# A router fused with part of the shared expert, and a new order of score tiles, in a macaron block

### What is the reference?

```python
def ffn(x):                       # 16384 tokens, H = 256, I = 512, E = 32
    shared = swiglu(x, shared_gate_w, shared_up_w, shared_down_w)
    logits = x @ gate_w                                # one expert per token
    ids, top = argmax(logits), max(logits)
    xs = (x * sigmoid(top)[:, None])[argsort(ids)]
    routed = swiglu_per_expert(xs, routed_*_w)         # ragged, sorted by expert
    return shared + routed[inverse order]

x = x + 0.5 * ffn(layernorm(x))
x = x + attention(layernorm(x))   # 16 heads of 16, |i - j| <= 128; returns its input plus the output
x = x + 0.5 * ffn(layernorm(x))
```

### What was edited?

`router` becomes `lead_ffn`: it computes the shared expert of the first `lead` chunks (16 of 32 in the first feed-forward, 8 in the second) and, between the slices of each, routes 2 or 4 chunks, one of them the next one that it computes. The weights are split there once and kept. `shared_ffn` with the scatter does the remaining 16 chunks of the first feed-forward and 13 of the second; the stage with the gather does 11 and adds the routed rows of the 21 others, on VectorE, where GpSimd added before. The scatter takes the places without a copy, in groups of 8 tiles not bound to chunks. In attention the tiles of scores for the maxima go in the order 0, 3, 1, 2 and each step takes half of a tile's pieces (1 of 2, or 2 of 4) at either of its two places.

```diff
+            return (i, m) if exists(i, m) else None
+        def routed_at(i, m):
+            at = (i, m - 1) if m else (i - 1, 3)
+            return at if exists(*at) else None
+        def scaled_at(i, m):
+            at = (i, m + 1) if m < 3 else (i + 1, 0)
+            return at if exists(*at) else None
+        def normed_at(i, m):
+            at = (i, m + 2) if m < 2 else (i + 1, m - 2)
+            return at if exists(*at) else None
...
+            for i in range(4):
+                body(i, i % 2, i // 2)
+            with eng.Fori(2, lead // 2 - 1) as i:
+                for v in range(2):
+                    body(2 * i + v, v, i)
+            for v in range(2):
+                body(lead - 2 + v, v, lead // 2 - 1)
...
+                def body(i, v, w):
+                    for k in range(per):
+                        if exists(i, k):
+                            pass_on(i, k)
+                        if k == 1:
+                            if positive(i):
+                                store(i - 1, 1 - v)
+                                if exists(i, 1):
+                                    load_added(i + 1, 1 - v)
+                            if fill:
+                                clear(i)
...
+                def root(i, k):
+                    u = side(i, k)
+                    pool.wait_ge(vare_ok, seq(i, k) + 1)
+                    pool.tensor_tensor(rstd[u][:], vare[u][:], neg_half[:], ALU.pow).then_inc(rstd_ok, 1)
+                def high(i, c, v):
+                    pool.wait_ge(xT_ok, seq(i, 1) + 1)
+                    if positive(c - 1):
+                        pool.wait_ge(gu_ps, KI * c - KI)
+                    hold(pool, pool_passed)
+                    pool.tensor_scalar(xT_hi[v][:], xT[side(i, 1)][:], 1.0, 0.0, ALU.mult, ALU.add).then_inc(hi_ok, 1)
+                def body(i, v, w):
+                    for m in range(KI):
+                        if m == 2 and exists(i, 1):
+                            high(i, i + 1, 1 - v)
+                        at = normed_at(i, m)
+                        if at:
...
+                def copy_turned(i, k):
+                    act.wait_ge(t_ok, seq(i, k) + 1)
+                    former = away(i, k, -2)
+                    if former:
+                        act.wait_ge(lg_ps, seq(i, k) - 1)
+                        if former[1] == 1:
+                            act.wait_ge(lo_ok, former[0] + 2)
+                    for n in range(KD):
+                        last = act.copy(xT[side(i, k)][:, n, :], psT[n][:])
+                    last.then_inc(xT_ok, 1)
...
+                def low(i, c, v):
+                    dve.wait_ge(hi_ok, c + 1)
+                    if positive(c - 1):
+                        dve.wait_ge(gu_ps, KI * c - KI)
+                    dve.tensor_tensor(xT_lo[v][:], xT[side(i, 1)][:], xT_hi[v][:].bitcast(F32), ALU.subtract).then_inc(lo_ok, 1)
...
+                    for m in range(KI):
+                        dve.wait_ge(act_ok, KI * i + m + 1)
+                        dve.wait_ge(gu_ps, KI * i + m + 1)
+                        if positive(KI * i + m - 1):
+                            dve.wait_ge(hlo_ok, KI * i + m - 1)
+                        dve.tensor_tensor(h[m % 2][:], act_g[m % 2][:], psU[m % 2][:], ALU.mult).then_inc(h_ok, 1)
+                        dve.wait_ge(hhi_ok, KI * i + m + 1)
+                        dve.tensor_tensor(h_lo[v][:, m, :], h[m % 2][:], h_hi[v][:, m, :].bitcast(F32),
+                                          ALU.subtract).then_inc(hlo_ok, 1)
+                        if m == 0 and positive(i):
+                            for j in range(J):
+                                add(i - 1, j, 1 - v, w if v else w - 1)
+                        if m == 2 and exists(i, 1):
+                            low(i, i + 1, 1 - v)
+                        for at, task in ((scaled_at(i, m), scale), (routed_at(i, m), route), (normed_at(i, m), norm)):
+                            if at:
+                                task(*at)
                 dve.wait_ge(consts, 2)
...
+                        former = {0: routed(i - 1, 0), 1: routed(i - 1, 1)}
+                    else:
+                        former = {0: routed(i - 1, 1), 1: routed(i - 1, 2)}
+                    pe.wait_ge(lo_ok, i + 1)
+                    for m in range(KI):
+                        if positive(KI * i + m - 1):
+                            pe.wait_ge(h_ok, KI * i + m - 1)
+                        ms = slice(m * P, (m + 1) * P)
+                        for n, dst, done in ((0, psG[m % 2], g_ps), (1, psU[m % 2], gu_ps)):
+                            g = 0
+                            for k in range(KD):
+                                for a, t in ((sw_hi, xT_hi), (sw_hi, xT_lo), (sw_lo, xT_hi)):
+                                    last = pe.matmul(dst[:], a[n][:, k, ms], t[v][:, k, :], start=(g == 0),
+                                                     stop=(g == 3 * KD - 1))
+                                    g += 1
+                            last.then_inc(done, 1)
+                        if m == 0 and positive(i):
+                            down(i - 1, 1 - v, former)
+                            former = {0: (y_ok, J * i - 1), 1: (y_ok, J * i)}
+                        at = routed_at(i, m)
+                        if at:
+                            logits(*at, former[lg_bank(*at)])
+                            former[lg_bank(*at)] = routed(*at)
+                        at = turned_at(i, m)
+                        if at:
+                            turn(*at)
+                    return former
+                turn(-1, 1)
                 pe.wait_ge(gw_in, 16)
...
+                def load_source(g):
+                    if g > 1:
+                        sp.wait_ge(scaled_ok, g - 1)
+                    sp.dma_start(source[g % 2][:], chunk(view(xn_d, GT), g)).then_inc(source_in[g % 2], 16)
+                def load_other(n):
+                    if n >= RING:
+                        sp.wait_ge(other_ok, n - RING + 1)
+                    sp.dma_start(other_y[n % RING][:], chunk(view(gather[0]), OTHERS[n])).then_inc(other_y_in[n % RING], 16)
...
+                def scale_rows(g):
+                    u, i = g % 2, g // 2
+                    pool.wait_ge(source_in[u], 16 * i + 16)
+                    if i:
+                        pool.wait_ge(sent[u], 16 * GT * i)
+                    pool.tensor_tensor(scaled[u][:], source[u][:],
+                                       scatter[1][:, g * GT:(g + 1) * GT].unsqueeze(2).broadcast_to([P, GT, D]),
+                                       ALU.mult).then_inc(scaled_ok, 1)
+                def send(g):
+                    pool.wait_ge(scaled_ok, g + 1)
+                    for j in range(GT):
                         pool.indirect_dma_start(
-                            out=scatter[0], out_offset=bass.IndirectOffsetOnAxis(ap=place_c[u][:, j:j + 1], axis=0),
-                            in_=moved[u][:, j, :], in_offset=None).then_inc(rows_moved[u], 16)
-                def scale_tokens(c, u, i):
...
+                def fetch(into, c, landed):
+                    for j in range(J):
+                        pool.indirect_dma_start(
+                            out=into[:, j, :], out_offset=None, in_=gather[1],
+                            in_offset=bass.IndirectOffsetOnAxis(ap=place[:, c * J + j:c * J + j + 1], axis=0)
+                        ).then_inc(landed, 16)
...
+                def fetch_other(n):
+                    u = n % RING
+                    if n >= RING:
+                        pool.wait_ge(other_out[u], 16 * (n // RING))
+                    fetch(other[u], OTHERS[n], other_in[u])
...
+                def add_other(n):
+                    u, i = n % RING, n // RING
+                    dve.wait_ge(other_y_in[u], 16 * i + 16)
+                    dve.wait_ge(other_in[u], 16 * J * i + 16 * J)
+                    dve.tensor_tensor(other[u][:], other[u][:], other_y[u][:], ALU.add).then_inc(other_ok, 1)
...
                         if m == 0 and positive(c):
                             for j in range(J):
                                 add(c - 1, j, 1 - u, i - 1 + u)
-                        if m == KI - 2 and not last:
+                        if m == 1 and gather:
+                            for n in others_at(c):
+                                add_other(n)
+                        if m == KI - 2 and not is_last(c):
...
         USES, USE_AT, PER_QUAD = [2, 4, 4, 2], [0, 2, 6, 10], 12
+        S_TILE, S_AT = [0, 3, 1, 2], [0, 4, 8, 2]
+        HALVES = {2: ((0,), (1,)), 4: ((0, 1), (2, 3))}
...
-                            uses = range(USES[t]) if within(b_) else range(0)
-                            maxima(b_, g_, t, uses[0:2])
+                            uses = HALVES[USES[S_TILE[t]]] if within(b_) else ((), ())
+                            maxima(b_, g_, S_TILE[t], uses[0])
                             jobs_at(st - 1, "b")
```

(115 more changed lines are left out.)

550 lines of the change are left out of this document (287 added, 263 removed).

### What does the profiler show before the change?

One profiled execution on the slowest core, in us unless ns is written; L12 is line 12 of the kernel. 1 busy time (PEld: TensorE's weight loads), 2 busy tenths in 40 slices (PEclk: granted clock), 3 DMA queues, 4 the chain that ended last, 5 costly groups with the idle time before them and its releaser, 6 DMA issues. The chain is left out here.

```text
span 5189.3 us, 103116 instructions
## 1 busy us (share of the span) xinstructions
PE 4637.7 (89%) x28124; PEld 3739.2 (72%) x28125; DVE 2908.8 (56%) x8494; ACT 1952.5 (38%) x4001; POOL 2334.5 (45%) x2285
## 2 busy tenths in 40 slices
PE   8599997999995999998999899989588799999788
PEld 8488886888884666666666666669477688888676
DVE  7755453333335777777777777768655233333444
ACT  1133332333332555555555555532122233333222
POOL 1133333455553554454455445421355355553653
PEclk9799998999997999999999999985799899999899
DMA  8744443333333554554455455436354334332653
GB/s 264 234 132 143 144 146 116 125 122 120 130 108 102 147 144 140 140 146 135 141 142 146 134 143 146 141 112 197 128 172 158 117 113 137 116 125 86 189 160 119
DMA packets 536612, 734.53 MB, mean 142 GB/s; under 512 B 44032, under 2 KB 395264, under 8 KB 536320
## 3 DMA queue, kind: packets, MB, share of 16 engines
q1 hardware_dynamic: 484096, 563.02, 35.5%
q0 software_dynamic: 52224, 167.82, 10.2%
HBM read 438.63 MB, written 289.93 MB: 140 GB/s over the span
## 5 line engine op out<-in xcount | busy, mean ns | idle before, releaser
L1680 DVE CUSTOM_DVE_ANT_0 at_masked<-at_psS,at_beyond 128x384 f32<-128x384 f32 (+1 forms) x2048 | 893.1, 486 | 411.5 <-PE at_psS L1801 405.7
L1561 ACT ACTIVATE at_probT<-at_psT 128x384 f32<-128x384 f32 x1024 | 449.4, 489 | 364.5 <-PE at_psT L1819 363.6
L1801 PE MATMUL at_psS<-at_k_st,at_q_st 96*128 96x384 f32 (+1 forms) x2048 | 564.2, 328 | 16.5 <-DVE at_nmax L1680 12.7
L1801 PEld LDWEIGHTS at_psS<-at_k_st,at_q_st 96*128 96x128 f32 x2048 | 383.0, 195 | 142.7 <-DVE at_nmax L1680 111.0
L1488 POOL TENSOR_SCALAR_AFFINE_SELECT at_probT<-at_probT 128x512 f32<-128x512 f32 x384 | 246.3, 642 | 498.6 <-ACT at_probT L1561 477.0
L1558 ACT ACTIVATE at_probT<-at_psT 128x512 f32<-128x512 f32 x512 | 278.1, 595 | 406.8 <-PE at_psT L1816 406.8
L1819 PE MATMUL at_psT<-at_q_st,at_k_st 98*128 98x384 f32 x1024 | 375.7, 388 | 58.0 <-issue 42.4
L1831 PE MATMUL at_psC<-at_probT,at_v_col 128*32 128x256 f32 (+1 forms) x4096 | 395.7, 451 | 4.0 <-issue 3.4
L1492 POOL TENSOR_SCALAR_AFFINE_SELECT at_probT<-at_probT 128x512 f32<-128x512 f32 x384 | 244.3, 636 | 236.8 <-ACT at_probT L1558 236.4
L1819 PEld LDWEIGHTS at_psT<-at_q_st,at_k_st 98*128 98x128 f32 x1024 | 198.9, 205 | 152.0 <-ACT at_probT L1561 81.1
L1003 DVE TENSOR_TENSOR f2e_h<-f2e_act_g,f2e_psU 128x512 f32<-128x512 f32 x148 | 101.7, 687 | 248.8 <-PE f2e_psU L1051 248.8
(11 more groups left out here) (384 smaller groups left out, 14068.1 us busy)
## 6 DMA issues: line engine op xcount, KB each, us to landing
stack_d<-at_pr_hi SPq DMA_DIRECT2D x128, 512.0 KB, 2.8
at_k_st<-stack_d SPq DMA_DIRECT2D x128, 384.0 KB, 4.9
at_q_st<-stack_d SPq DMA_DIRECT2D x256, 192.0 KB, 5.5
stack_d<-at_pr_lo SPq DMA_DIRECT2D x128, 256.0 KB, 3.2
grouped_d<-zeros SPq DMA_DIRECT2D x20, 1024.0 KB, 7.5
f2e_x<-grouped_d SPq DMA_DIRECT2D x148, 128.0 KB, 2.1
routed_d<-f2e_o SPq DMA_DIRECT2D x148, 128.0 KB, 1.7
f1e_x<-grouped_d SPq DMA_DIRECT2D x144, 128.0 KB, 2.1
```

The lines of the kernel that those rows point to most:

```text
L1561: act.activation(probT[t][:, i, :], bank[:, 0:3 * P], ACT.Exp).then_inc(ex_ok, 1)
L1680: last = dve.tensor_tensor_reduce(masked[(USE_AT[t] + i) % S_BANKS][:, n * 2 * P:n * 2 * P + w].rearrange("p (a c) -> p a c", c=P), psS[(U ...
L1801: last = pe.matmul(psS[(USE_AT[t] + i) % S_BANKS][:, n * 2 * P:n * 2 * P + w], q_st[g][0:ROWS, head, t * P:(t + 1) * P], k_st[g][0:ROWS, h ...
```

### How fast was the old version?

| what | before |
|---|---|
| time, median of 3 runs | 5191.82 us (5186.88 to 5194.12) |
| the profiled execution: time, span | 5190.84 us, 5189.3 us |
| PE (TensorE) busy | 4637.7 us, 89% |
| DVE (VectorE) busy | 2908.8 us, 56% |
| ACT (ScalarE) busy | 1952.5 us, 38% |
| POOL (GpSimd) busy | 2334.5 us, 45% |
| granted TensorE clock, mean | 0.94 |

### What happened to the run time?

The edit saved 2.4% of the run time.

The changed kernel takes 5068.68 us (median of 4 runs, 5054.89 to 5075.68) beside 5190.4 us for the kernel before on the same chip: ratio 0.9762, 95% interval 0.974 to 0.9784. Its profiled execution spans 5067.2 us at a mean granted clock of 0.951.

A forecast was written before the change was run, and what follows sets the result against it. The prediction took TensorE to bound the kernel where nothing interrupts it, with slower stages around. Gains of 28 us (first feed-forward), 75 (second) and 25 (attention) sum to 128, giving 5062 us, range 4970 to 5130.

The forecast's parts named there:

- GpSimd stretches VectorE: Second feed-forward's shared stages: GpSimd's work stretches h_lo to 1459 ns instead of 879; its sums move to VectorE.
- Chunks in the shared stages: Shared stages after: 16 chunks with the whole scatter 355 us; second feed-forward 13 x 22.5 + 12 and 11 x 22.5 + 20.
- The fused groups: Fused stages: 25 us a group with two routed chunks (16 x 25 = 400), 36 with four (8 x 36 + 15 = 303).
- The sums before the change: Stages before: first feed-forward 195 + 588 = 783 us, its router priced as the second; second 195 + 380 + 376 = 951.
- The fusion as a source of gain: Both feed-forwards: router laid under shared chunks, counted within gains of 28 us in the first and 75 us in the second.
- Attention: Attention keeps PE busy 60.1 of 65 us; an even number of pieces per step should return about 25 us.
- The serial rival: Fused groups made serial by VectorE's in-order queue: 36 and 55 us, 330 us more, about 5390 us; chance of slower 0.05.

### Why was the prediction right, and where its parts were not?

The total was forecast at 5062 us and measured at 5068.7, a gain of 122 us where 128 had been summed. The main cause of the measured gain is that GpSimd's tensor instructions hold up VectorE's h_lo (the low part of the product h, which the down product needs) far less in the shared stages of the second feed-forward. That feed-forward gave 92 of the 122 us; attention gave 14 and the first feed-forward 17. Its gather stage is free of the meetings (h_lo 1459 to 699 ns on average), its scatter stage in part (1266 to 997 ns, TensorE's waits for the y sums behind h_lo 31.6 to 8.0 us). A smaller part, 12 us with the fusion undone, comes from the starts of these stages, which no longer load and split the weights. That the total came within 7 us is partly luck: its parts were off by up to 75 us, and the errors cancelled.

**GpSimd stretches VectorE: right, and larger than priced.** Before, the scaling of the scattered tokens (3.6 us) met the first h_lo of most chunks, and the sums of the gathered rows (4.6 us) met others; h_lo took up to 4.2 us and 4.8 us instead of 0.69, and TensorE waited. The 879 ns that the forecast took as the undisturbed mean were stretched too: with no meetings it is 692. With one wait added to the kernel before, which only shifts the scaling, that scatter stage fell from 363.4 to 318.8 us; with one wait added to the changed kernel, which brings the meeting back, its first scatter stage rose from 313.0 to 371.4 us. With the sums put back on GpSimd, in the kernel with the fusion undone, the gather stage rose from 314.5 to 391.1 us. The Trainium skill, page "SBUF — State Buffer", section "SBUF: two separate sides", says that VectorE and GpSimd share a pair of ports under an exclusive lock, which a VectorE operation with two SBUF inputs and a GpSimd operation that reads SBUF cannot hold at once. The traces agree: an h_lo that starts 0.66 us into a scaling ends 0.55 us after it, while h, which reads one operand from PSUM, keeps its 687 ns (in the changed kernel's second scatter stage nine h ran wholly inside a GpSimd tensor instruction, and none took more than 691 ns).

**Chunks in the shared stages: 22.2 to 22.5 us were taken, too slow.** The forecast carried over the pace of the scatter stage before. From first product to last y that was 21.3 us a chunk (340.3 over 16), and 18.4 when the one added wait kept the scaling off the first h_lo, so the pace of before was the meeting and not the work. After the change the first scatter stage took 18.6 us a chunk (297.6 over 16), the second 19.3 (250.9 over 13) and the gather stage 20.1 (221.6 over 11). The second scatter stage gave some of it back: its chunks were done at 4037 us, but GpSimd's scatter ran to 4065, and TensorE stood idle 33.7 us until the experts began.

**The fused groups: 25 us with two routed chunks was too fast, 36 us with four was right.** A fused group is one shared chunk with the routing of two or four chunks between its slices. The first fused stage took 475.1 us where 400 had been put, 29.7 us a group. The trace has TensorE busy 24.0 us a group (383.3 over 16), so it was the waits that had been left out: 92 us in which it stood idle, 37.0 of them for y sums and 27.2 for h_lo, which here take their usual 0.69 us but stand in VectorE's queue behind the norm, scaling and routing. That the queue's order makes these waits is read from the trace, not tested. The second fused stage took 299.6 where 303 had been put.

**The sums before the change were off too.** The forecast took them from windows that are not the stages: the 195 us put for a router begin 45 us inside attention, where the second router took 180.5. It priced the first feed-forward's two stages at 783 us (they took 805.2) and put 755 for after (788.1, the fused stage 75 over and the scatter stage 42 under): 17 us gained, 28 forecast. It priced the second's three at 951 (920.2) and put 876 for after (828.0): 92 gained, 75 forecast.

**The fusion as a source of gain: right in the first feed-forward only, and hidden in the total.** The forecast put the router "under shared chunks" and counted that as gain. With the fusion alone undone, the first feed-forward without its experts takes 862.5 us instead of 832.4, so there the fusion saves 30 us; in the second it saves nothing (871.8 and 872.3). Yet with the fusion undone the whole kernel is faster, 5030.2 us, ratio 0.9702 against 0.9762, because attention takes 1788.0 us instead of 1851.8. Most of those 64 us are not the fusion's work but the position of attention's code behind it: with the fusion kept and that code moved by 139 instructions, attention is 59 us shorter (the 10.5 us of the added instructions taken off), the ratio is 0.9673, and its interval overlaps that of the kernel without the fusion.

**Attention: 25 us forecast, 13.6 measured, by two larger parts.** The forecast expected the even number of pieces in a step to return idle time of TensorE. The even order of score tiles is worth 54 us (with the old order put back, attention takes 1906.0 us instead of 1851.8): weight loads of scores waited 111.4 us for the maxima and then 13.5. Against that stand 41 us by which attention got longer in the changed kernel with the old order (1865.4 to 1906.0). The forecast had no term for it. In the changed kernel the code of TensorE's loop is loaded again in each of 13 passes, and TensorE stops in each for up to 4.2 us and then up to 3.0 us, 75 us in all, with the granted clock at 0.90 to 0.95 in most of the windows where it stops. With the loop moved by 139 instructions the loads and these stops cease in the loop, attention takes 1803.3 us, and the kernel 5021.2 us. The kernel before loaded as much code (131 packets in attention, 132 after) but had one such stop in a pass (42.4 us). That the second stop makes the 41 us fits these numbers (29.3 us with the old order) and was not tested by itself. The Trainium skill, page "Runtime: NRT & Kernel Launch", section "Instruction fetch mechanics", describes a store of 128 KiB for TensorE, 2048 instructions, refilled in blocks of 16 KiB, and a stop where the target of a taken branch lies outside a window of two blocks. The packets of 16 KB and the stops agree. The window of two blocks does not: with the loop moved, no packet is loaded in its passes, though a pass has 1626 instructions in the trace and two blocks hold 512 by the page's figures. That such a loop is held in one position and not in another is shown only by these runs, and why stays open.

**The serial rival fell.** It said that VectorE's queue, in order, makes the fused groups serial. They would have had to take 36 and 55 us; they took 29.7 and 37.5.

### What carries over to other kernels?

Where two engines can hold each other up, when an instruction runs may matter more than how long: look for one instruction whose longest duration is several times its median, see what the other engine ran at that moment, and move that by one wait to a stretch where the first has none of the kind. A stage that was slow for such a reason is not a price for the same work elsewhere. When a stage whose code did not change gets slower, compare the instruction packets and the waits for issue of both traces early; here the packets alone would have hidden it (131 before, 132 after, but one stop in a pass and then two). Undoing one part of a change also moves the code behind that part: the run with the fusion undone made the fusion look like a loss, until a run that only moved the code showed where the time had gone.

### What was not expected of the hardware?

- The position of a loop alone was worth 59 us of 1852 in attention: 132 packets of code in one position, 24 in another, the 10.5 us of the instructions that moved it taken off.
- Work that is free of the beat does not always avoid meetings: the same scatter stage took 313.0 us with h_lo at 764 ns in one execution and 330.8 us at 998 ns in another of the same code, apart from the code moved in attention. One trace of each cannot tell whether that is chance or the moved code.
- The router's instructions took the same time at either granted clock. In the kernel before, the first router's window is granted 1.00 (2.4 GHz) and the second's 0.50 (1.2 GHz), and both have a weight load every 0.21 to 0.23 us; a weight load of the logits takes 333 ns on average in both routers. In the fused stage the same load takes 196 ns. The two windows, then the load in both routers, then in the fused stage:

```profile
65.00:130.00 65.00, 62.05 (x288) 60.59 (x287) 55.82 (x228) 12.89 (x24) 12.09 (x12) 1.00 0.89 288
3510.00:3575.00 65.00, 64.28 (x303) 63.53 (x303) 58.43 (x241) 13.78 (x26) 13.06 (x13) 0.50 0.66 203
```

```profile
L284 PEld LDWEIGHTS f1r_psL<-f1r_gw,f1r_xnT 128*128 128x128 f32 x512 | 113.0, 333 | 0.0
L284 PEld LDWEIGHTS f2r_psL<-f2r_gw,f2r_xnT 128*128 128x128 f32 x512 | 113.0, 333 | 0.0
```

```profile
L478 PEld LDWEIGHTS f1r_psO<-f1r_gw,f1r_xT 128*128 128x128 f32 x512 | 63.6, 196 | 4.2 <-issue 1.6
```

What sets that pace, if not the granted clock, or whether the clock on record is right in that window, stays open.
